# Fewer, larger loads at the start, another owner for two weight remainders, and new instruction orders in a cross-attention and FFN block

**Profiler page.** How to read it: one execution, slowest core, us unless ns; L and a number is a source line. 1 busy time by engine, 2 the same in 40 slices (tenths; PEclk the granted TensorE clock), 3 DMA queues, 4 the chain that set the end, 5 groups by cost and what they waited for, 6 DMA issues and landing times.

```text
span 103.7 us, 2933 instructions; the slowest of 8 cores (101.3 to 103.7 us)
## 1 busy us (share of the span) xinstructions
PE 97.0 (94%) x1186; PEld 62.6 (60%) x1186; DVE 63.4 (61%) x234; ACT 50.8 (49%) x98; POOL 42.3 (41%) x46
## 2 busy tenths in 40 slices
PE   4999999998989988999999998999999999999980
PEld 1344483555724435554464546799786999985860
DVE  0357956675989755697861705057896366777331
ACT  1307859948148657728464396225443436453000
POOL 4030199999996354993450070781020000000500
PEclk9999999999999999999999999999999999999998
DMA  2999999960068786436701779900000000000121
GB/s 39 287 177 350 326 341 339 330 237 2 4 145 209 247 261 194 173 60 254 273 31 32 273 260 261 375 28 3 6 0 0 6 0 0 6 0 0 67 85 51
DMA packets 4748, 14.85 MB, mean 143 GB/s; under 512 B 640, under 2 KB 1664, under 8 KB 4608
## 3 DMA queue, kind: packets, MB, share of 16 engines
q1 hardware_dynamic: 4304, 14.27, 43.3%
q10 hardware_dynamic: 432, 0.41, 1.4%
HBM read 14.14 MB, written 0.52 MB: 141 GB/s over the span
## 4 chain that ended last, share of the span: by engine, by line
PE 73%; DMA 8%; DVE 8%; ACT 3%; POOL 2%; SPq 2%; issue 1%; ACTq 0%; POOLq 0%
PE mxb L779 14%; PE quad L795 10%; PE mxb L610 9%; PE quad L779 7%; PE avb L727 6%; PE quad L706 5%; DMA st_f<-in_down_w 5%; PE quad L713 3%; PE avb L639 3%; DMA qs<-nm 3%; PE quad L752 3%; PE mxb L686 2%; PE mxb L678 2%; DVE junk L522 2%; SPq L255 2%; PE tpb L734 2%
## 5 line engine op out<-in xcount | busy, mean ns | idle before, releaser
L522 DVE CUSTOM_DVE_ANT_0 junk<-mxb,mask_q 128x256 bf16<-128x256 f32 x64 | 23.4, 420 | 6.8 <-PE mxb L686 4.1
L418 ACT ACTIVATE ws<-quad 128x1024 f32<-128x1024 f32 x16 | 16.2, 1026 | 8.9 <-PE quad L713 7.4
L610 PE MATMUL mxb<-warm_pe 128*128 128x512 bf16 x44 | 13.3, 459 | 1.3 <-POOL warm_pe L289 1.3
L706 PE MATMUL quad<-mask_k,ident_b 128*128 128x512 bf16 x32 | 9.7, 383 | 0.9 <-DMA qs<-nm 0.9
L795 PE MATMUL quad<-wd,f_h 128*128 128x256 fp8e4 (+1 forms) x36 | 9.8, 308 | 0.0
L442 ACT ACTIVATE th<-mxb,tanh_s 128x128 f32<-128x128 f32 x16 | 5.0, 366 | 9.7 <-PE mxb L779 9.7
L795 PE MATMUL quad<-wd,f_l 128*128 128x256 fp8e4 (+1 forms) x36 | 9.8, 308 | 0.0
L610 PEld LDWEIGHTS mxb<-warm_pe 128*128 128x128 bf16 x44 | 4.7, 113 | 7.7 <-issue 3.7
L727 PE MATMUL avb<-ws,va 128*32 128x128 f32 x256 | 9.3, 277 | 0.0
L349 POOL TENSOR_TENSOR yt<-yt,x 128x256 f32<-128x256 f32 x2 | 1.4, 724 | 19.1 <-DVE yt L588 19.1
L779 PE MATMUL mxb<-h_h,wu 128*128 128x128 f16 x64 | 8.0, 219 | 0.0
(11 more groups left out here) (160 smaller groups left out, 235.6 us busy)
## 6 DMA issues: line engine op xcount, KB each, us to landing
st_f<-in_gate_w SPq DMA_DIRECT2D x3, 768.0 KB, 5.3
st_f<-in_up_w SPq DMA_DIRECT2D x3, 768.0 KB, 5.6
st_f<-in_down_w SPq DMA_DIRECT2D x2, 768.0 KB, 6.3
st_wq<-in_Wq_t SPq DMA_DIRECT2D x4, 256.0 KB, 8.3
st_wo<-in_Wo_t SPq DMA_DIRECT2D x1, 1024.0 KB, 10.3
st_wq<-in_gate_w SPq DMA_DIRECT2D x1, 768.0 KB, 5.4
st_wo<-in_up_w SPq DMA_DIRECT2D x1, 768.0 KB, 5.9
st_wq<-in_down_w SPq DMA_DIRECT2D x1, 768.0 KB, 8.7
```

Of the source, the lines that this page charges most:

```text
L418: act.activation(ws[:, n % WS, :, :, :, :].rearrange("p b k j q -> p b (k j q)"), quad[:, score_banks(n), :], ACT.Exp, scale=1.0 / SSC).th ...
L522: last = dve.tensor_tensor_reduce(junk[:, n % 4, i, :], mxb[:, b, L * i:L * (i + 1)], mask_q[:, t, :], 1.0, -3.4e38, ALU.add, ALU.max, mx[ ...
L610: mm(mxb[:, 0, :], warm_pe[:, 0:P], warm_pe[:, :], start=True, stop=True)
L706: mm(quad[:, banks.start + b, :].rearrange("p (k j q) -> p k j q", k=2, j=2), ident_b[:, :], mask_k[:, :, tile(t)].rearrange("p k (o q) -> ...
```

**Old kernel.**

| what | value |
|---|---|
| time, median of 2 runs | 105.32 us (105.15 to 105.48) |
| the profiled execution's own time | 105.72 us |
| its span on the slowest core | 103.7 us (cores 101.3 to 103.7 us) |
| TensorE matmuls, busy | 97.0 us (94%), x1186, the warm ones included |
| VectorE, ScalarE, GpSimd, busy | 63.4, 50.8, 42.3 us |
| HBM read, written | 14.14 MB, 0.52 MB |

**Computes.**

```python
x = x + tanh(g_xattn) * xattn(layernorm(x), ctx, mask, padding)   # x, ctx: (8, 256, 512) float32
x = x + tanh(g_ffn) * ffn(layernorm(x))

def xattn(X, E):                      # 32 query heads of 16, 8 key/value groups
    q, k, v = X @ Wq.T + bq, E @ Wk.T + bk, E @ Wv.T + bv
    scores = q @ k.T / sqrt(16); masked by both masks with -inf
    return softmax(scores) @ v @ Wo.T + bo

def ffn(X):                           # 512 -> 1536 -> 512, weights rounded to fp8
    return ((silu(X @ gate * gate_scale) * (X @ up * up_scale)) @ down) * down_scale
```

**Change tried.** x is loaded by one DMA instead of two, with rows 2p and 2p+1 on partition p (the mask's rows and the stored output follow that order); the context by one instead of two; Wk and Wv by one, on ScalarE's queue; Wq by two instead of four. VectorE makes the remainders of Wq's chunks 0 and 1, GpSimd those of 2 and 3. All five lists are reordered. TensorE's list has 51 instead of 44 `warm`, its first projection is q's chunk 0 and k comes after it.

```diff
@@ -52,27 +52,27 @@
 
 
 SP_ORDER = order("""
-    x*2 c*2 wq sel wq masks wq wv wq wo slab*2 rows put slab put slab put slab put slab put slab put slab put
-    slab put slab*3 y*4
+    x c wq sel masks wq wo slab*2 rows put slab put slab put slab put slab put slab put slab put slab put slab*3
+    y*4
 """)
 PE_ORDER = order("""
-    warm*14 xT warm*9 xT warm*9 k q*2 spk warm*8 spq warm*4 mxh*2 q*2 mxh q*2 mxh spq q*2 spq mxh*2 mrow v mxh v
-    mxh*2 spq warmm*2 mrow mxh*2 sc mxh sc mxh*2 mrow wt sc mxh*2 sc wt mxg mrow sc*2 mxg wt*2 sc mxg sc mrow wt
-    mxg wt*2 denT mxg wt mrow sc attT mxg sc wt denT mxg sc*2 mxg wt mrow wt*2 attT out mrow out denT sc*2 attT
-    sc wt sc x2T wt*3 out gu denT gu attT gu out gu*2 down x2T gu*7 down*5
+    warm*17 xT warm*12 xT warm*6 q*2 warm*9 k warm*7 spk q*3 spq q*2 mxh*2 q spq mxh*2 warmm*2 spq mxh*2 mrow v
+    mxh spq mxh v mxh mrow mxh sc mxh sc mxh*2 wt sc mrow mxh*2 wt sc mxh wt mxg mrow wt sc mxg denT sc wt mxg sc
+    mrow sc mxg wt attT wt mxg wt mrow sc mxg denT sc wt mxg sc mrow sc mxg wt*2 attT wt out mrow out sc*2 denT
+    sc*2 wt*2 attT x2T wt*2 out denT gu*2 attT gu out gu*2 down x2T gu*7 down*5
 """)
 ACT_ORDER = order("""
-    ld_ident ld_wk ld_cols warm xh wk ch gates xh ch wq*2 kh mask_k qh wq spk wq wv spq_lo wo*2 qh*2 spq qh spq
-    nm spq nm exp*2 nm exp*2 nm exp*2 un exp nm exp nm un exp ath exp*3 nm un ath nm exp*2 ath exp*2 h2h un th*2
-    ath fh th fh*2 th*2 fh*2 h2h th*2 fh th fh th fh th fh th fh th fh*2
+    ld_ident ld_cols warm ld_wkv ch*2 xh gates wq*2 xh mask_k wq*2 qh wk wv wo kh wo spk qh spq_lo qh*2 spq*2 nm
+    spq nm exp*3 nm exp nm un exp*3 nm exp ath un nm exp*3 nm exp ath un nm exp*4 ath h2h un th*2 fh ath th fh*2
+    th*2 fh*2 h2h th*2 fh th fh th fh th fh th fh th fh*2
 """)
 DVE_ORDER = order("""
-    stats1 ln1 stats1 xl ln1 wk cl columns xl cl wq gates kl ql spk spq_hi mx*3 ql mx ql*2 mx*3 v mx*17 atT mx*3
-    atl mx atT mx*4 atl x2 atT stats2 ln2 atl h2l atT ga ff ga atl ff fl ga fl ff x2 fl stats2 ga ff ln2 ga ff
-    fl*2 h2l ga ff ga ff fl ga ff fl ga fl ff ga ff fl ga fl ff ga fl ff fl y*4
+    stats1*2 ln1 cl*2 xl columns ln1 wq*2 gates xl ql wk kl spk ql spq_hi ql mx*4 ql mx*4 v mx*12 atT mx*4 atl
+    mx*4 atT mx*4 atl x2 stats2 atT ln2 atl h2l atT ga ff ga fl atl ff ga fl ff x2 fl stats2 ga ff ln2 ga fl ff
+    fl h2l ga ff ga fl ff ga ff fl ga ff fl ga fl ff ga fl ff ga fl ff fl y*4
 """)
 POOL_ORDER = order("""
-    power1*2 mask_q wql*3 wvl wo cast wo cast*4 xb cast*4 power2 cast*3 power2 ya*2
+    power1*2 mask_q wql*2 wvl wo cast*2 xb wo cast*7 power2 cast*3 power2 ya*2
 """)
 CAST_BY = {"Pool": tuple(range(12)), "DVE": (), "ACT": ()}
 DOWN = [(0, range(0, 6), 0), (0, range(6, FT), 0), (1, range(0, 6), 0), (1, range(6, FT), 0), (1, range(0, 6), 1),
@@ -94,7 +94,7 @@
         eng.wait_ge(sem, count)
 
 
-def xattn_ffn(nc, x, ctx_t, masks_in, cols_in, rows_in, Wq_t, Wk_t, Wv_t, Wo_t, gate_w, up_w, down_w, ident_in, sel_in,
+def xattn_ffn(nc, x, ctx_t, masks_in, cols_in, rows_in, Wq_t, Wkv_t, Wo_t, gate_w, up_w, down_w, ident_in, sel_in,
               out):
     f32, f16, bf16 = mybir.dt.float32, mybir.dt.float16, mybir.dt.bfloat16
     f8, u8 = mybir.dt.float8e4, mybir.dt.uint8
@@ -109,7 +109,7 @@
 
 
         st_wq, st_wo = sb("st_wq", [P, CHUNKS, KT, P], f32), sb("st_wo", [P, KT, D], f32)
-        st_wk, st_wv = sb("st_wk", [P, KT, KV], f32), sb("st_wv", [P, KT, KV], f32)
+        st_wkv = sb("st_wkv", [P, 2, KT, KV], f32)
         wq_h, wq_l = sb("wq_h", [P, CHUNKS, KT, P], f16), sb("wq_l", [P, CHUNKS, KT, P], f16)
         wo_h, wo_l = sb("wo_h", [P, KT, D], f16), sb("wo_l", [P, KT, D], f16)
         wk_h, wk_l = sb("wk_h", [P, KT, KV], f16), sb("wk_l", [P, KT, KV], f16)
@@ -170,9 +170,8 @@
         gu_banks = [mxb[:, u % 2, :] for u in range(FU)]
         gu_banks += [quad[:, 2, :], quad[:, 3, :], mxb[:, 0, :], mxb[:, 1, :], quad[:, 2, :], quad[:, 3, :]]
 
-        ld_x, ld_c = [sem(f"ld_x{t}") for t in range(TT)], [sem(f"ld_c{i}") for i in range(2)]
-        ld_wk, ld_wv, ld_wo = sem("ld_wk"), sem("ld_wv"), sem("ld_wo")
-        ld_wq = [sem(f"ld_wq{m}") for m in range(CHUNKS)]
+        ld_x, ld_c, ld_wkv, ld_wo = sem("ld_x"), sem("ld_c"), sem("ld_wkv"), sem("ld_wo")
+        ld_wq = [sem(f"ld_wq{i}") for i in range(2)]
         ld_ident, ld_sel, ld_cols, ld_rows, ld_masks = (sem(f"ld_{n}") for n in ("ident", "sel", "cols", "rows", "masks"))
         ld_f = [sem(f"ld_f{i}") for i in range(3 * SLABS)]
 
@@ -257,17 +256,15 @@
 
             for name, n in SP_ORDER:
                 if name == "x":
-                    sp.dma_start(xin[:, n, :], x[tile(n), :]).then_inc(ld_x[n], 16)
+                    sp.dma_start(xin[:, :, :], x.rearrange("(p t) d -> p t d", t=TT)).then_inc(ld_x, 16)
                 if name == "c":
-                    sp.dma_start(cin[:, 2 * n:2 * n + 2, :], ctx_t[:, 2 * n:2 * n + 2, :]).then_inc(ld_c[n], 16)
+                    sp.dma_start(cin[:, :, :], ctx_t).then_inc(ld_c, 16)
                 if name == "wq":
-                    sp.dma_start(st_wq[:, n, :, :], Wq_t[n]).then_inc(ld_wq[n], 16)
+                    sp.dma_start(st_wq[:, 2 * n:2 * n + 2, :, :], Wq_t[n]).then_inc(ld_wq[n], 16)
                 if name == "sel":
                     sp.dma_start(sel[:, :, :, :], sel_in).then_inc(ld_sel, 16)
                 if name == "masks":
                     sp.dma_start(masks_u8[:, :], masks_in).then_inc(ld_masks, 16)
-                if name == "wv":
-                    sp.dma_start(st_wv[:, :, :], Wv_t).then_inc(ld_wv, 16)
                 if name == "wo":
                     sp.dma_start(st_wo[:, :, :], Wo_t).then_inc(ld_wo, 16)
                 if name == "rows":
@@ -280,7 +277,7 @@
                     t, half = divmod(n, 2)
                     part = slice(half * L, (half + 1) * L)
                     sp.wait_ge(y_sum[t], half + 1)
-                    sp.dma_start(out[tile(t), part], yt[:, t, part]).then_inc(stored, 16)
+                    sp.dma_start(out.rearrange("(p t) d -> p t d", t=TT)[:, t, part], yt[:, t, part]).then_inc(stored, 16)
             sp.wait_ge(stored, 16 * 2 * TT)
 
         @block.gpsimd
@@ -316,10 +313,10 @@
                     pool.wait_ge(ld_ident, 16)
                     pool.tensor_copy(ident_b[:, :], ident[:, :]).then_inc(ident_ready, 1)
                 if name == "wql":
-                    m = n + 1
+                    m = n + 2
                     low(wq_high, m + 1, st_wq[:, m, :, :], wq_h[:, m, :, :], wq_l[:, m, :, :], SWQK, wq_low[m])
                 if name == "wvl":
-                    low(wv_high, 1, st_wv[:, :, :], wv_h[:, :, :], wv_l[:, :, :], SWVO, wv_low)
+                    low(wv_high, 1, st_wkv[:, 1, :, :], wv_h[:, :, :], wv_l[:, :, :], SWVO, wv_low)
                 if name == "wo":
                     k = slice(2 * n, 2 * n + 2)
                     low(wo_high, n + 1, st_wo[:, k, :], wo_h[:, k, :], wo_l[:, k, :], SWVO, wo_low)
@@ -358,22 +355,22 @@
             for name, n in ACT_ORDER:
                 if name == "ld_ident":
                     act.dma_start(ident[:, :], ident_in).then_inc(ld_ident, 16)
-                if name == "ld_wk":
-                    act.dma_start(st_wk[:, :, :], Wk_t).then_inc(ld_wk, 16)
+                if name == "ld_wkv":
+                    act.dma_start(st_wkv[:, :, :, :], Wkv_t).then_inc(ld_wkv, 16)
                 if name == "ld_cols":
                     act.dma_start(cols[:, :], cols_in).then_inc(ld_cols, 16)
                 if name == "warm":
                     act.wait_ge(consts_pool, 1)
                     act.activation(warm[:, :], warm[:, :], ACT.Exp)
                 if name == "ch":
-                    act.wait_ge(ld_c[n], 16)
+                    act.wait_ge(ld_c, 16)
                     act.activation(ch[:, 2 * n:2 * n + 2, :], cin[:, 2 * n:2 * n + 2, :], ACT.Copy).then_inc(c_high, 1)
                 if name == "wk":
-                    high(ld_wk, st_wk[:, :, :], wk_h[:, :, :], SQK, wk_high)
+                    high(ld_wkv, st_wkv[:, 0, :, :], wk_h[:, :, :], SQK, wk_high)
                 if name == "wv":
-                    high(ld_wv, st_wv[:, :, :], wv_h[:, :, :], SWVO, wv_high)
+                    high(ld_wkv, st_wkv[:, 1, :, :], wv_h[:, :, :], SWVO, wv_high)
                 if name == "wq":
-                    high(ld_wq[n], st_wq[:, n, :, :], wq_h[:, n, :, :], SWQK, wq_high)
+                    high(ld_wq[n // 2], st_wq[:, n, :, :], wq_h[:, n, :, :], SWQK, wq_high)
                 if name == "wo":
                     high(ld_wo, st_wo[:, 2 * n:2 * n + 2, :], wo_h[:, 2 * n:2 * n + 2, :], SWVO, wo_high)
                 if name == "xh":
@@ -464,7 +461,7 @@
 
             for name, n in DVE_ORDER:
                 if name == "stats1":
-                    dve.wait_ge(ld_x[n], 16)
+                    dve.wait_ge(ld_x, 16)
                     tile_stats(0, n, xin)
                 if name == "ln1":
                     normalise(0, n, xn, xin)
```

(13 more changed lines are left out.)

**Estimate beforehand.** The prediction took TensorE's list to bound the kernel. It summed 105.3 us, plus 1.3 (first scores about 1 us later, one maxima group 0.33 us behind them), minus 1.0 for closed gaps, to 105.6 us, range 104.1 to 107.0.

**Effect.** Run time went up by 6.4%.

The change made the kernel slower: 113.19 us, median of 11 runs (111.49 to 121.75), against 105.5 us, median of 10; the ratio is 1.064 with a 95% interval of 1.0588 to 1.0691, so 112.2 us (1.064 x 105.5) and a loss of 6.7 us. The ratio is taken over the runs in the faster of the two states in which this chip executes a program; medians and ranges are over all runs. The prediction had 105.6 us, 104.1 to 107.0.

What follows compares the result with a forecast made beforehand.

Steps and rivals of the forecast that it cites:

- What bounds the kernel: Whole kernel: TensorE's list bounds it, matmuls busy 97.0 of 103.7 us; 73.5 us follow the first scores, only reordered.
- The larger loads are covered by warm matmuls: Before the first scores: larger loads land while TensorE runs warm matmuls, so they save time only if its list shortens.
- The sum of TensorE's list: Start to spread of k: warm matmuls, transposes, q's chunk 0 and k add up to 20.0 us, 4.7 later than 15.28.
- Most of it comes back: Spread of k to first scores: of 4.7 us most is won back by closer packing; first scores about 1 us later.
- VectorE's last maxima of the first tile: First tile's reductions: 32 at 0.37 us at best, about 12 us from about 24, end near 36.5 us, as before.
- The 1 us of gaps that was to be won up to the FFN: Up to the FFN: closer packing gives back perhaps 1 us of the gaps, the -1.0 in the sum.
- 0.7 was to be won: Behind the first scores: one maxima group moved there costs 0.33 us, closer packing gives back perhaps 1 us.
- The strongest way to the other side: Up to the FFN: nearly all gaps close, first scores stay at 30.2, about 1.5 us go: 103.8 us.

**Why the prediction was wrong.**

The prediction had 105.6 us, no change that matters; the kernel took 6.4% longer than before (ratio 1.064, interval 1.0588 to 1.0691). The prediction had the longer list of TensorE in its sum; it took every operand as ready, and so left out waits of 2.0 to 5.0 us by core that do not come back. The main cause is TensorE's way to the spread of k under the new lists: k stands behind q's chunk 0 with 16 warm matmuls around it, and Wk's high part and remainder stand behind q's chunk 0 on ScalarE and VectorE, so that they start only when q is done. The new lists under the loads of before cost 5.1 us by themselves (ratio 1.0479). With the new loads kept, but Wk's two pieces moved ahead, k's own high part taken early and the 16 warm matmuls left out, the kernel took 107.9 us and the loss fell from 6.4% to 2.5%: 4.1 of the 6.7 us. The rest, about 2.7 us (1.6 to 3.8 by the interval), goes with the late landing of the larger loads, which no run shows alone to be its cause: in that kernel the cores on which x came at 6.3 to 6.5 us reach their first scores at 32.1 to 32.3 us, those with x at 4.7 to 5.6 at 30.2 to 30.9.

**What bounds the kernel.** The prediction said that TensorE's list bounds the kernel and that 73.5 us follow the first scores, which the change only reorders. That held: on the slowest core 74.0 us follow them, and in all eight kernels the time is the latest core's first scores plus 75 to 78 us. Nearly all of the loss is ahead of them: they start at 32.9 to 35.5 us by core, where they started at 29.3 to 30.2, and on the slowest core that is 5.4 of the 5.8 us by which its span grew.

**The larger loads are covered by warm matmuls.** The prediction said that they land on a stretch that TensorE fills with warm matmuls, and so priced their landing at nothing. This step failed. It held for neither x nor Wq. The single load of x was there at 4.5 to 7.1 us, the first of two at 3.8 to 4.3 before, and on four cores TensorE stood 0.9 to 2.9 us before its first transposes. The list has a share in that: with the loads of before under the new lists TensorE stood 0.6 to 2.1 us there on seven cores, since VectorE now takes the statistics of both tiles first. Wq's first load came 10.5 to 13.1 us into the span, and since ScalarE and VectorE take its two chunks before the second tile of x, q's chunk 0 waited another 0.5 to 2.4 us on every core. On the core that waited longest the granted clock was 0.52 afterwards, and the 12 matmuls took 2.69 us, not 1.42. Under the lists of before the new loads alone cost 8.3 us (ratio 1.0784): Wk, landing with Wv, came 12.2 us after its issue on the slowest core, and that list wanted it second. The page of before showed the DMA engines busy 9 tenths in slices 2 to 8, the very stretch on which the loads were to ride.

**The sum of TensorE's list.** The prediction added up TensorE's pieces and got 20.0 us for the spread of k. It came at 21.0 to 23.6 us. The pieces were priced well: less the time that TensorE stood before it, the spread is at 18.2 to 20.2 us on the eight cores. (Only the start was dear: 17 warm matmuls were put at 8.3 us, where 7.3 and three at 0.23 make 8.0, and they ended at 6.9 to 7.9.) What the sum put at nothing is the waits, and this is the step that failed: 2.0 to 5.0 us by core, of which 0.2 to 2.9 for the normalised x, 0.5 to 2.4 ahead of q's chunk 0 and up to 1.5 ahead of k. On the slowest core they are 3.4 us, and 1.3 us more went into matmuls at the lower clock. The sum took every piece as ready when TensorE reached it; the lists of ScalarE and VectorE, which make the operands, were not followed. Followed on a core that waited little (core 0), they show k bound by them: q's chunk 0 from 13.47, its high part from 15.47, Wk's high part from 15.82, its remainder from 16.47 for 1.58 us, k at 18.11, with TensorE idle for 1.23 us before it in spite of nine warm matmuls:

```profile
13.47 0.27 PE L636 MATMUL tpb<-xh,wq_h 128*128 128x256 f16 x1 [0.53 <-DVE xl L478]
...
18.11 0.28 PE L623 MATMUL avb<-ch,wk_h 128*128 128x256 f16 x1 [1.23 <-DVE wk_l L486]
```

That is also why the 16 warm matmuls, though they are 3.7 us of TensorE's list, save nothing when only they are left out (112.4 to 116.3 us in four runs): behind q's chunk 0 there are two ways to k, the warm matmuls and the operands, on that core 1.2 us apart, and both have to be shortened. Wk's pieces moved ahead with the warm matmuls kept was not tried.

**Wk's remainder has no fixed price.** The prediction left it out; before, it took 0.69 us, with GpSimd idle. After, it takes 0.92 to 1.59 us by core, beside GpSimd's work on weights; core 4 (start us, us, engine, line, operation):

```profile
18.95 1.17 POOL L298 TENSOR_TENSOR wq_l<-st_wq,wq_h 128x512 f16<-128x512 f32 x1
19.07 1.59 DVE L486 SCALAR_TENSOR_TENSOR wk_l<-st_wkv,wk_h 128x512 f16<-128x512 f32 x1
...
20.07 1.06 POOL L295 TENSOR_SCALAR st_wkv<-st_wkv 128x512 f32<-128x512 f32 x1
```

GpSimd's scaling of 128x512 took 1.06 us there and 0.62 when alone. The Trainium skill, "SBUF — State Buffer", Who interferes with whom, says that a VectorE instruction with two inputs in SBUF contends with a GpSimd instruction that reads SBUF, over a pair of ports that it calls an exclusive lock; the trace agrees, with 0.9 us more for the remainder on core 4, though no run takes GpSimd's work away to show it. Placed early in the list, between the second tile of x and the gates, the same instruction took 0.71 to 1.11 us by core.

**Most of it comes back.** The prediction said that most of the later start of k is won back before the first scores. The kind was right and the size nearly so: from the spread of k to the first scores it is 11.9 us on the slowest core and was 14.9, so 3.0 us come back, where the prediction counted 3.7 (4.7 later at k, 1.0 at the first scores). But it is 11.9 us on all eight cores, however late k was: the waits ahead of k do not come back at all. What failed is what was put on top: that VectorE's last maxima of the first tile would come near 36.5 us as before. On core 4 the last of those reductions starts at 43.59 (35.77 on the slowest core before), since the last groups stand in TensorE's list behind scores that wait for their put, 1.49 us once. The 1 us of gaps that was to be won up to the FFN did not come either: 74.0 us against 73.5. Added up for the slowest core, 3.6 us at the spread of k, 0.7 that did not come back and 1.2 behind the first scores (0.5 lost where 0.7 was to be won) are 5.5 of the 5.9 us by which the profiled execution (111.49 us) exceeds the forecast.

**The strongest way to the other side** was put at 103.8 us, faster. The loss lay on the other side, to which the prediction gave a chance of 0.16 and no mechanism: it asked what shorter waits could give, and not what each new piece waits for.

**What to carry to other kernels.**

When in-order lists are rearranged, adding up the bounding engine's list gives only a lower bound; follow each piece's operands back through the lists of the engines that make them and to the landing of their load, and take the later of the two. Two ways that end at the same wait must be shortened together: leaving out the fillers alone, or moving the pieces of x alone, gave nothing, and shortening both ways at k gave 4.1 us. Merging loads did not help the pieces that were needed first, on a stretch where the DMA engines were busy already: the first rows of x came at 4.5 to 7.1 us instead of 3.8 to 4.3, together with rows that nobody wanted yet.

**What the runs showed that was not expected.**

- How late the single load of x lands differs by core, 4.5 to 7.1 us into the span in the changed kernel and 4.6 to 7.0 in the one with the loads alone; the first of the two loads before landed at 3.8 to 4.3 on all eight cores. Why some cores are late by 2 us was not found.
- 2.36 us without a matmul, on one core, were followed by a granted clock of 0.52 instead of 1.00 for the next 2.47 us, while another core stood 2.91 us and kept 1.00; without the 16 warm matmuls it stood at 0.50 for over 9 us on a core.
- x split again brought its first tile at 3.6 to 4.5 us into the span on seven cores, and the context later: 7.9 to 9.1 us after its issue by core, 5.8 to 8.4 in the changed kernel. The gain at the first piece was paid by the next one.
